# Preparation stage of a decoder layer: tap loads on two queues, the table loaded between, two units of x loaded before self-attention

**Profile.** The page is one execution under the profiler, slowest core; times in us unless marked ns, Lnnn a source line. Parts: engine busy times, 40 slices in busy tenths (PEclk is TensorE's granted clock), DMA queues, the critical chain, the costliest instruction groups (busy, mean ns, idle before and its releaser), DMA issues. The chain is left out here.

```text
span 1183.3 us, 29491 instructions
## 1 busy us (share of the span) xinstructions
PE 1023.3 (86%) x9223; PEld 763.2 (65%) x9223; DVE 839.9 (71%) x2209; ACT 752.5 (64%) x1399; POOL 586.5 (50%) x801
## 2 busy tenths in 40 slices
PE   2799999999999999677777745799999999999965
PEld 1355555555555555445555434799999999999931
DVE  2799999999999999327677765466666566566647
ACT  2688888888888888355666544455555555555526
POOL 2545555555555555104777777244444444444434
PEclk9799999999999999778787757799999999999988
DMA  2000000000000000042232112111111111111157
GB/s 48 10 11 10 10 10 9 9 9 9 9 9 9 9 0 2 1 135 72 89 125 90 46 44 67 45 48 48 46 46 48 45 47 48 43 49 45 37 185 244
DMA packets 70808, 55.11 MB, mean 47 GB/s; under 512 B 11206, under 2 KB 63568, under 8 KB 70752
## 3 DMA queue, kind: packets, MB, share of 16 engines
q1 hardware_dynamic: 50560, 33.13, 10.0%
q0 software_dynamic: 8416, 16.93, 4.3%
q10 hardware_dynamic: 11776, 4.36, 1.4%
HBM read 32.68 MB, written 22.16 MB: 46 GB/s over the span
## 5 line engine op out<-in xcount | busy, mean ns | idle before, releaser
L495 DVE SCALAR_TENSOR_TENSOR near<-ps,c_cw,near 128x512 f32<-128x512 f32 x256 | 177.3, 743 | 21.6 <-ACT near L403 21.6
L1467 DVE TENSOR_TENSOR f_hidden<-ps,f_silu 128x512 f32<-128x512 f32 x135 | 93.4, 692 | 130.4 <-ACT f_silu L1442 113.4
L1374 POOL DMA_INDIRECT results<-f_y,f_place x135 | 134.9, 999 | 33.6 <-POOL f_gate L1372 19.9
L878 POOL DMA_INDIRECT rows<-row,to x128 | 126.1, 985 | 42.8 <-issue 42.8
L271 PE MATMUL ps<-near,qT 128*64 128x512 f32 x512 | 138.3, 619 | 10.4 <-DVE near L503 10.3
L1437 ACT COPY f_w<-w_all 128x512 f32 x135 | 83.6, 619 | 97.1 <-PE ps L1412 96.1
L1398 PE MATMUL ps<-f_xT,f_w 128*128 128x128 f32 x1080 | 143.7, 276 | 0.0
L1403 PE MATMUL ps<-f_xT,f_w 128*128 128x128 f32 x1080 | 143.5, 276 | 0.0
L1412 PE MATMUL ps<-f_w,f_hidden 128*128 128x128 f32 x1080 | 142.7, 275 | 0.0
L177 POOL TENSOR_TENSOR near<-kpad,c_cw 128x1024 f32<-128x1024 f32 x64 | 121.9, 1926 | 28.8 <-ACT kpad L384 28.8
L1398 PEld LDWEIGHTS ps<-f_xT,f_w 128*128 128x128 f32 x1080 | 132.6, 193 | 0.0
(11 more groups left out here) (206 smaller groups left out, 1909.2 us busy)
## 6 DMA issues: line engine op xcount, KB each, us to landing
f_row<-rows SPq DMA_DIRECT2D x135, 65.0 KB, 1.8
c_parts<-results SPq DMA_DIRECT2D x16, 512.0 KB, 5.1
w_natural<-in_L_ffn_w SPq DMA_DIRECT2D x24, 256.0 KB
x_in<-in_x SPq DMA_DIRECT2D x16, 256.0 KB, 2.8
ctx_in<-in_ctx SPq DMA_DIRECT2D x16, 256.0 KB
out<-c_done ACTq DMA_DIRECT2D x16, 256.0 KB, 5.0
results<-f_y,f_place POOLq DMA_INDIRECT x135, 2.3
rows<-row,to POOLq DMA_INDIRECT x128
```

The source lines that it names most:

```text
L495: nc.vector.scalar_tensor_tensor(out=near[half][:, :, j, :], in0=ps_k, scalar=consts["cw"][:, o, 1:2], in1=near[half][:, :, j, :], op0=ALU ...
L878: pool.indirect_dma_start(rows, bass.IndirectOffsetOnAxis(to[p][:, t, n:n + 1], 0), row[p][:, t, n, :], None).then_inc(scattered[p], 16)
L1374: pool.indirect_dma_start(results, bass.IndirectOffsetOnAxis(place[s][:, 0:1], 0), y[s][:], None, bounds_check=last_place, oob_is_err=Fals ...
L1467: nc.vector.tensor_tensor(hidden[p][:], ps_3[p], silu[p][:], ALU.mult).then_inc(hidden_done, 1)
```

**Starting point.**

| | before |
|---|---|
| median of three runs | 1186.82 us |
| the profiled execution | 1185.02 us |
| its span | 1183.3 us |
| its mean granted TensorE clock | 0.926 |
| busy: PE, DVE, ACT, POOL | 86%, 71%, 64%, 50% |
| first issue of self-attention | 16.02 us from the span's start |

**Reference program.**

```python
def reference(x, ctx, ...):
    # 16 heads of 8; conv_w is [16, 16, 3]
    Q, K, V = (split_heads(x @ W.T + b) for W, b in ((Wq, bq), (Wk, bk), (Wv, bv)))
    scores = einsum('bhqd,bhkd->bhqk', Q, K) / sqrt(8)
    scores = conv1d(scores, conv_w, channels=heads, along=keys, padding=1) + conv_b
    out = einsum('bhqk,bhkd->bqhd', softmax(scores), V)
    x = layernorm(x + out @ Wo.T + bo)
    x = layernorm(x + cross_attention(x, ctx, ...))   # scores / sqrt(128)
    x = layernorm(x + top2_experts(x, gate_w, w1, w2, w3))
    return x
```

**Change tried.** Eight of the sixteen tap loads (heads 8 to 15) are issued by SyncE instead of ScalarE. SyncE also loads the first two units of x in preparation, the first ahead of its taps and the second behind them, with the cross-attention weights after that. `x_in` and its semaphores are now made outside the two stages, and self-attention starts its loads with units 2 and 3. ScalarE issues its small loads in another order, part of them behind its taps; after the issues it loads the activation table of Exp by an instruction of its own, and it no longer waits for the taps. VectorE still does.

```diff
@@ self_attention
-            for e in range(2):
-                for p in range(2):
-                    load(2 * e + p, p)
+            for p in range(2):
+                load(2 + p, p)
             with sp.Fori(2, UNITS // 2) as two:
@@ prepare
+        def load_taps(engine, heads):
+            for i in heads:
+                engine.dma_start(consts["cw"][DH * i:DH * i + DH, :, :],
+                                 dram["L0_attn_conv_w"][:, i, :].unsqueeze(0).to_broadcast([DH, H, KS])
+                                 ).then_inc(taps_w, 16)
         @block.sync
         def _(sp):
             for n, name in enumerate(("Wq", "Wk", "Wv", "Wo")):
                 sp.dma_start(natural[:, n, :], dram["L0_attn_" + name]).then_inc(attn_w, 16)
             sp.dma_start(gate_w[:], dram["L0_ffn_gate_w"]).then_inc(attn_w, 16)
+            sp.dma_start(x_in[0][:], x_tiles[:, 0:XG, :]).then_inc(x_landed[0], 16)
+            load_taps(sp, range(H // 2, H))
+            sp.dma_start(x_in[1][:], x_tiles[:, XG:2 * XG, :]).then_inc(x_landed[1], 16)
             for name, to in (("Wq", "xwq"), ("Wk", "xwk"), ("Wv", "xwv")):
                 sp.dma_start(consts[to][:], dram["L0_xattn_" + name]).then_inc(cross_w, 16)
             sp.wait_ge(cross_w, 48)
         @block.scalar
         def _(act):
-            for name, to in (("L0_attn_bo", "bo"), ("L0_xattn_bv", "xbv")):
-                act.dma_start(consts[to], row(dram[name])).then_inc(small, 16)
             act.dma_start(bvs[:], column(dram["L0_attn_bv"])).then_inc(small, 16)
             act.dma_start(bqs[:, 0:1], column(dram["L0_attn_bq"])).then_inc(small, 16)
             act.dma_start(bqs[:, 1:2], column(dram["L0_xattn_bq"])).then_inc(small, 16)
             act.dma_start(consts["bk"], column(dram["L0_attn_bk"])).then_inc(small, 16)
+            load_taps(act, range(0, H // 2))
+            act.dma_start(consts["cb"], row(dram["L0_attn_conv_b"])).then_inc(small, 16)
+            act.dma_start(consts["bo"], row(dram["L0_attn_bo"])).then_inc(small, 16)
             act.dma_start(consts["xbk"], column(dram["L0_xattn_bk"])).then_inc(small, 16)
-            act.dma_start(consts["cb"], row(dram["L0_attn_conv_b"])).then_inc(small, 16)
-            for i in range(H):
-                act.dma_start(consts["cw"][DH * i:DH * i + DH, :, :],
-                               dram["L0_attn_conv_w"][:, i, :].unsqueeze(0).to_broadcast([DH, H, KS])
-                               ).then_inc(taps_w, 16)
+            act.dma_start(consts["xbv"], row(dram["L0_xattn_bv"])).then_inc(small, 16)
+            act.preload_act_table(ACT.Exp)
             act.wait_ge(small, 8 * 16)
-            act.wait_ge(taps_w, H * 16)
             nc.scalar.mul(consts["bq"], bqs[:, 0:1], 1.0 / float(np.sqrt(np.float32(DH))))
@@ decoder
+        with ExitStack() as inputs:
+            x_in = [inputs.enter_context(nc.sbuf_tensor(f"x_in{p}", [P, XG, D], F32)) for p in range(2)]
+            x_landed = [ctx.enter_context(nc.semaphore(f"x_landed{p}")) for p in range(2)]
+            prepare(nc, ps, consts, dram, x_in, x_landed)
+            self_attention(nc, ps, consts, dram, x_all, x_in, x_landed)
```

More of the change, by code:

```diff
@@ L27 @@
 BT = P // S
+XG = 4
 PAIRS = H // 2
@@ L63, in stage, with self_attention @@
     return u
-def self_attention(nc, ps, consts, dram, x_all):
-    TG = 4
+def self_attention(nc, ps, consts, dram, x_all, x_in, x_landed):
+    TG = XG
     UNITS = T // TG
@@ L82, in sem @@
             return ctx.enter_context(nc.semaphore(name))
-        x_in = [tile(f"x_in{p}", [P, TG, D]) for p in range(2)]
         xT = [tile(f"xT{p}", [P, TG * P]) for p in range(2)]
@@ L117, in self_attention @@
         ps_x = ps[:, 7, :]
-        x_landed = [sem(f"x_landed{p}") for p in range(2)]
         zeroed, xb_done = sem("zeroed"), sem("xb_done")
@@ L580, in _, with prepare @@
             skewed(dve, UNITS, LAG, START, body)
-def prepare(nc, ps, consts, dram):
+def prepare(nc, ps, consts, dram, x_in, x_landed):
     with ExitStack() as ctx:
@@ L607, in prepare @@
         bias_mm = sem("bias_mm")
+        x_tiles = dram["x"].rearrange("(t b) s e -> (b s) t e", b=BT)
         block = ctx.enter_context(nc.Block())
@@ L1628, in decoder @@
         consts["ready"] = ctx.enter_context(nc.semaphore("constants_ready"))
-        prepare(nc, ps, consts, dram)
-        self_attention(nc, ps, consts, dram, x_all)
+        with ExitStack() as inputs:
[3 more added lines that the diff above has]
+            self_attention(nc, ps, consts, dram, x_all, x_in, x_landed)
         carried = tile("carried", [P, E])
```

**Effect.** Run time stayed within half a per cent, down by 0.2%.

| | before | after |
|---|---|---|
| median of 22 runs | 1186.28 us | 1183.83 us |
| lowest to highest | 1183.76 to 1187.29 | 1181.65 to 1185.38 |
| ratio | | 0.998, 95% interval 0.9974 to 0.9987 |
| span of the profiled execution | 1183.3 us | 1181.5 us |
| start of self-attention's first ScalarE copy (`xT`) | 19.90 us | 18.29 us |

The kernel became 2.45 us faster by the medians. The interval of the ratio is worth 1.5 to 3.1 us of 1186.28.

The account below looks back on a forecast made before the run. Preparation was taken as bound by ScalarE's queue of transfer issues, not arithmetic. Gains of 2.5 us there and 0.4 us from early x sum to 2.9 us off 1186.82, giving 1183.8 us, range 1181.0 to 1186.8.

Parts of the forecast that it names:

- 2.5 us in preparation: Preparation: moved taps and a table load hidden under the last load end the stage near 13.5 us, 2.5 us earlier.
- 0.4 us from the early x: First unit of self-attention: 2.7 us of x's landing already hidden but for about 0.4 us; memsets of vbd become the limit.
- within 0.3%: Whole kernel: measured time differs from before by no more than 0.3%; chance 0.60.
- The issues moved off ScalarE: Preparation, ScalarE's queue: eight taps, about 3.1 us of issues, leave it; its sixteen remaining issues end near 7.7 us.
- the last broadcast would land 3 to 4.1 us after its issue: Preparation, end of ScalarE's loads: the broadcast issued near 7.2 us lands 3 to 4.1 us later, near 10.9.
- The steps behind it: End of preparation: weight copies, bias matmul and addition take 2.58 us until self-attention's first issue.
- The shift is passed on: From self-attention's start to kernel end: the earlier start is passed on whole, 2.9 us or 0.25% of 1186.82.
- The slower side: Preparation: x holds last loads until near 14 us, second table load of 1.28 us; time 1188.5 us; slower chance 0.05.

**Why the prediction was right, and where its sum was not.**

The prediction was 1183.8 us, a gain of 2.9 us made of 2.5 us in preparation and 0.4 us from the early x, with "within 0.3%" as the likeliest case; measured were 1183.83 us and a gain of 2.45 us (0.2%; the interval of the ratio, 0.9974 to 0.9987, is worth 1.5 to 3.1 us). The direction and the rough size came out, by reasons that held in part. One term of the sum did not hold: preparation became 1.25 us shorter, half of the 2.5. That the time itself was met to 0.03 us is luck. The traces account for 1.61 us of gain, the interval is wide enough for this and for the forecast 2.9, and the forecast started from 1186.82, while the median of the 22 runs before is 1186.28.

**The main cause of the gain is the activation table.** Before, ScalarE loaded it for 1.28 us after the last tap had landed, with its scalings and weight copies waiting behind it. Now it is loaded from 7.73 to 9.01 us while the last loads are still under way. With this alone added to the kernel before, and nothing else of the change, self-attention started at 14.77 us; with the whole change it started at 14.78; before at 16.03. The Trainium skill, "ScalarE: Activation LUTs", section "What ACT_TABLE_LOAD costs", gives about 1283 ns for the load; the trace agrees with 1.28 us.

**The issues moved off ScalarE were right, the gain from them was not there.** ScalarE's last issue was forecast to end near 7.7 and ended at 7.70, against 10.83 before. But the first instruction that needs all small loads and taps started at 12.22, against 12.19 before: 3.1 us of issue time went, and nothing landed earlier. The step that failed is that the last broadcast would land 3 to 4.1 us after its issue, near 10.9. It took 4.9 us and landed near 12.2. The steps behind it held: from the last load to the start of self-attention it took 2.56 us, with 2.58 forecast.

**What held it back are mostly the broadcasts themselves.** `bo` and `xbv` read one row of 512 bytes 128 times. With 128 distinct rows of other tensors read in their place (the two biases then hold other values), in the same bytes, packets and order, the last load landed 1.68 us earlier (10.54 instead of 12.22), and SyncE's weight load of the same moment landed in 2.9 us instead of 4.5. Had this been so in the change, its preparation would have ended at 13.10 and not at 14.78; the forecast was 13.5. The many small packets of the taps have a smaller share: with runs of 48 values instead of 3 the last load landed 0.82 us earlier. The shares were tried one at a time and need not add up. The 4.1 us of the forecast had been measured on the same broadcast at the head of the queue; what adds 0.8 us at its new place is not separated. Whether the memory or the transfer engines make the repeated reading slow was not tried.

**Neither the early x nor the order explains it alone.** Without x in preparation the last load landed only 0.19 us earlier (12.03). With the two broadcasts at the head of ScalarE's queue, as before, it landed at 12.03 as well: the eight taps behind them then took 3.93 us to issue instead of 3.20, and the first weights arrived 1.9 us later. Both together were not tried. So splitting the issues over two queues gave nothing against the kernel before. The Trainium skill, "DMA: Bandwidth & Descriptors", section "Rules for kernel authors", says that spreading transfers over the issuing engines does not help bandwidth and saves issue time only, since they run on the same transfer engines; the trace agrees: 3.1 us of issue time saved, 0.03 us later landing.

**The early x was sized right, for the reason given, but its price was left out.** Its 2.7 us of landing could leave the path only as far as the memsets of `vbd` allow, and the forecast was 0.4 us. In the trace the first `xT` copy comes 3.51 us after self-attention's start (14.78 to 18.29) instead of 3.87 (16.03 to 19.90), 0.36 us less, and its releaser is now the memset. The net worth within the change, measured by taking the early x out, is 0.44 us on that mark (18.73 instead of 18.29). But added alone to the kernel before, the early x stretched the sixteen tap issues from 6.21 to 7.79 us, and the `xT` copy came 1.34 us later than before (ratio 1.001, 1.0 to 1.0019). The last load landed at 13.88 there and at 12.22 in the change. So the rearranged loads, the split taps among them, have a use that the forecast did not name: they keep 1.66 us of that price away.

**The shift is passed on.** The traces of before and after show 1.25 + 0.36 = 1.61 us at the first `xT` copy, 1.5 at the start of cross-attention, 1.9 at the start of the final sum and 1.8 at the end of the span. Single traces do not prove this: with the table load alone the lead grew from 1.19 us at the `xT` copy to 2.8 at the final sum, though nothing was changed in between. The times of all runs bear it out better. Seven kernels (the change and six variants of it or of the kernel before) moved the `xT` copy by amounts between 1.34 us later and 3.29 us earlier, and each one's time moved by as much, within its interval. The 2.45 us between the medians are above 1.61, but the interval begins at 1.5 us, so nothing more has to be explained.

**The slower side did not come.** It needed both the x in front to hold back the last loads until 14 us and a second table load. The first of these is real: with the early x alone the last load landed at 13.88. In the change it landed at 12.2, and the trace has one table load in preparation.

**What to carry to other kernels.**

When an engine's issues of small loads end a stage, look at when the loads land, not only at when they are issued: 3.1 us of issues were moved away here and the last load landed at the same time, because the landing of a slow load, the repeated reading of one row, had become the limit. The part that did pay was putting fixed work of the waiting engine (a table load of 1.28 us) into the time in which it waits anyway. Before prefetching into an earlier stage, see which other wait of the later stage then ends last (here the memsets kept 2.3 of 2.7 us), and what the prefetch does to the loads beside it (alone, it delayed the last of them by 1.7 us).

**What the runs showed of the hardware that was not expected.**

- A broadcast that reads one row of 512 bytes 128 times cost more here than reading 128 rows: `xbv` landed 4.9 us after its issue, and 3.3 us with distinct rows, with equal bytes and packets. Loads on the other queue gained as much (4.5 to 2.9 us).
- The time of an issue depends on what is in flight: sixteen equal tap issues took 6.21 us, and 7.79 us with 512 KB of x beside them.
- A small load can be slow beside others: with the broadcasts in front, `xbk`, half a KB, issued at 8.15, took 3.9 us and was the last to land, near 12.0; in the change the first load of this size, `biases_v`, took 2.4 us. Which of its neighbours delayed it is not shown.
